# Eight-core attention block: P.V grouped into four visits of a unit, one ring of four PSUM banks, six buffered P pairs

## The diff under test

- P.V of a unit is no longer issued one step behind its scores, but in four visits of three steps each, after steps 3, 6, 9 and 11 (steps 0 to 2, 3 to 5, 6 to 8, 9 to 11). The row sums stand right beside such a visit.
- P has six buffers of a pair of tiles (both heads of a step). The first key block of a half is no longer exponentiated into the row-sum tile itself: the first addition adds two P pairs. GpSimd masks and adds both heads in one instruction (`cut`, `add`); in the first half it also makes one more masked copy, of the first triangle.
- The row-maximum chunks and all other jobs share one ring of four PSUM banks. The far chunk of a row comes first and its maximum is the starting value of the near one, so the joining operation goes.
- The other work of a unit is put at other steps. The output projection of a unit's first half moves into the unit itself.
- At the start the projection weights are loaded behind the first half of x, ahead of the rest. Rotation starts per projection and not per pair of them, and the bias product reads a broadcast column.
- A scratch area for DMA descriptors is set to 2048.

```diff
-P_BUFS = 4
+PAIRS = 6
+BANKS = 4
 def tiles_of_unit():
@@ -40,7 +41,24 @@
 TILES = tiles_of_unit()
 STEPS = len(TILES) // 2
-CHUNKS = [(h, t, lo) for h in range(2) for t in range(NT) for lo in range(0, P * (t + 1), HALF)]
+FAR = NT // 2
+CHUNKS = [(h, t, lo) for h in range(2)
+          for t, lo in ([(t, 0) for t in range(FAR, NT)] + [(t, 0) for t in range(FAR)] + [(t, HALF) for t in range(FAR, NT)])]
+def on_diagonal(n):
+    half, j, h = TILES[n]
+    return P * j >= HALF * half
+def adds_through(step):
+    unit, s = divmod(step, STEPS)
+    if step < 0:
+        return 0
+    done = [sum(TILES[2 * i][1] > 0 for i in range(k + 1)) for k in range(STEPS)]
+    return unit * done[-1] + done[s + int(TILES[2 * s][1] == 0)]
...
-FFN_AT = ((0, "ffs"), (2, "ffx"), (4, "ffk"), (7, "ffr"), (9, "ffv"))
-FFN_BESIDE = {NP - 3: 2, NP - 2: 3}
-MAX_COUNT = (0, 0, 1, 1, 3, 3, 1, 4, 4, 4, 3, 0)
+FFN_AT = ((0, "ffs"), (1, "ffx"), (4, "ffk"), (7, "ffr"), (8, "ffv"))
+FFN_BESIDE = {NP - 2: 2, NP - 1: 3}
+MAX_COUNT = (0, 0, 1, 4, 2, 3, 4, 2, 2, 4, 2, 0)
 assert sum(MAX_COUNT) == len(CHUNKS)
+def values(u, first, count):
+    return [("pv", dict(n=n, u=u)) for n in range(2 * first, 2 * first + 2 * count)]
...
-    at_step = {s: [] for s in range(STEPS)}
-    at_step[0] += v_steps[1:]
-    if u % 2 and u + 3 < NP:
-        at_step[4].append(("wvload", dict(u=u + 3)))
-        at_step[8].append(("wv", dict(u=u + 3)))
+    work = {s: [] for s in range(STEPS)}
+    late = {s: [] for s in range(STEPS)}
+    v_jobs = [("vproj", dict(k=2 * (u % 2) + k, u=u - u % 2 + 2)) for k in range(2)] if u - u % 2 + 2 < NP else []
+    if has_after_next:
+        for half, (first, second) in enumerate(((0, 1), (7, 8))):
+            work[first].append(("proj", dict(half=half, part=0, u=nnu)))
+            work[second] += [("proj", dict(half=half, part=1, u=nnu)), ("radd", dict(half=half, u=nnu))]
+        work[6].append(("hi", dict(half=0, u=nnu)))
+        work[6].append(("lo", dict(half=0, u=nnu)))
+        work[10].append(("hi", dict(half=1, u=nnu)))
+        work[11].append(("lo", dict(half=1, u=nnu)))
+    if has_third:
+        work[0].append(("wload", dict(u=u + 3)))
+        work[9].append(("whi", dict(u=u + 3)))
+        work[10].append(("wlo", dict(u=u + 3)))
     if u in FFN_BESIDE:
         for s, kind in FFN_AT:
-            at_step[s].append((kind, dict(f=FFN_BESIDE[u])))
+            work[s].append((kind, dict(f=FFN_BESIDE[u])))
+    work[2] += v_jobs[:1]
+    work[11] += v_jobs[1:]
+    if u % 2 and u + 3 < NP:
+        work[8].append(("wvload", dict(u=u + 3)))
+        work[11].append(("wv", dict(u=u + 3)))
     if has_prev:
-        at_step[1] += [("sum", dict(half=1, u=pu)), ("norm", dict(half=1, u=pu))]
-        for k, s in enumerate((4, 5, 9, 10)):
-            at_step[s].append(("oproj", dict(k=k, u=pu)))
+        for s, k in ((5, 2), (6, 3)):
+            work[s].append(("oproj", dict(k=k, u=pu)))
+        late[3] += [("sum", dict(half=1, u=pu)), ("norm", dict(half=1, u=pu))]
+    for s, k in ((9, 0), (10, 1)):
+        work[s].append(("oproj", dict(k=k, u=u)))
     if not has_next:
-        at_step[7] += [("sum", dict(half=0, u=u)), ("norm", dict(half=0, u=u))]
-        at_step[10] += [("oproj", dict(k=k, u=u)) for k in range(2)] + [("store", dict(k=k)) for k in range(2)]
-    if has_after_next:
-        for half, (first, second, added) in enumerate(((2, 3, 4), (5, 6, 7))):
-            at_step[first] += [("proj", dict(half=half, part=0, u=nnu))]
-            at_step[second] += [("proj", dict(half=half, part=1, u=nnu)), ("rope", dict(half=half, u=nnu))]
-            at_step[added] += [("radd", dict(half=half, u=nnu))]
-        at_step[5].insert(0, ("hi", dict(half=0, u=nnu)))
-        at_step[6].insert(0, ("lo", dict(half=0, u=nnu)))
-        at_step[10].append(("hi", dict(half=1, u=nnu)))
-    if has_third:
-        at_step[0].append(("wload", dict(u=u + 3)))
-        at_step[7].append(("whi", dict(u=u + 3)))
+        work[11] += [("store", dict(k=k)) for k in range(2)]
+    if has_next:
+        work[11].append(("mt", dict(u=nu)))
+    late[3] += values(u, 0, 3)
+    late[6] += values(u, 3, 3) + [("sum", dict(half=0, u=u)), ("norm", dict(half=0, u=u))]
+    late[9] += values(u, 6, 3)
+    late[11] += values(u, 9, 3)
     ev = []
     if has_next:
-        ev += [("operands", dict(u=nu))]
-    ev += v_steps[:1]
-    if has_prev:
-        ev += last_values(pu)
-        ev += [("sum", dict(half=0, u=pu)), ("norm", dict(half=0, u=pu))]
+        ev.append(("operands", dict(u=nu)))
     for s in range(STEPS):
-        qk = [("qk", dict(n=n, u=u)) for n in (2 * s, 2 * s + 1)]
-        pv = [("pv", dict(n=n, u=u)) for n in (2 * s - 2, 2 * s - 1)] if s else []
         count = MAX_COUNT[s] if has_next else 0
         maxima = [("max", dict(idx=sum(MAX_COUNT[:s]) + k, u=nu)) for k in range(count)]
-        places = (qk[:1], qk[1:], at_step[s], pv)
-        for place, work in enumerate(places):
-            ev += work
-            if place >= len(places) - count:
-                ev.append(maxima.pop(0))
-    if has_next:
-        ev.append(("mt", dict(u=nu)))
-    if has_third:
-        ev.append(("wlo", dict(u=u + 3)))
-    if has_after_next:
-        ev.append(("lo", dict(half=1, u=nnu)))
+        ev.append(("qk", dict(n=2 * s, u=u)))
+        ev += maxima[:1]
+        ev.append(("qk", dict(n=2 * s + 1, u=u)))
+        ev.append(("cut", dict(n=2 * s + 1, u=u)))
+        if s:
+            ev.append(("add", dict(n=2 * s - 1, u=u)))
+        elif has_prev:
+            ev.append(("add", dict(n=2 * STEPS - 1, u=pu)))
+        ev += maxima[1:2] + work[s] + maxima[2:] + late[s]
     return ev
-def last_values(u):
-    return [("pv", dict(n=n, u=u)) for n in (2 * STEPS - 2, 2 * STEPS - 1)]
...
-    ev = [("xload", dict(half=0)), ("xload", dict(half=1)), ("weights", {}), ("ln", dict(half=0)), ("ln", dict(half=1))]
-    ev += [("xt", dict(half=half, c=c)) for half in range(2) for c in range(CK)]
-    ev += weights_of(0) + [("wvload", dict(u=0)), ("wv", dict(u=0)), ("spread", {})]
-    ev += proj(0, 0) + [half_("rope", 0, 0), half_("radd", 0, 0), v(0), half_("hi", 0, 0), half_("lo", 0, 0)]
-    ev += proj(1, 0) + [half_("rope", 1, 0), half_("radd", 1, 0), v(1)] + weights_of(1) + [("ffs", dict(f=0)), ("ffx", dict(f=0))]
-    ev += [half_("hi", 1, 0), half_("lo", 1, 0), ("operands", dict(u=0))]
-    ev += [v(2), ("bo", {})] + proj(0, 1) + [half_("rope", 0, 1), half_("radd", 0, 1)]
-    ev += [("ffk", dict(f=0)), ("ffr", dict(f=0))] + mx(0, 6)
-    ev += [half_("hi", 0, 1), half_("lo", 0, 1), ("xb", {})]
-    ev += proj(1, 1)[:1] + mx(6, 8) + proj(1, 1)[1:] + [half_("rope", 1, 1), half_("radd", 1, 1)] + mx(8, 12)
+    ev = [("xload", dict(half=0)), ("wload", dict(u=0)), ("xload", dict(half=1)), ("turns", {}), ("wvload", dict(u=0)), ("weights", {})]
+    ev += [("stats", dict(half=0)), ("ln", dict(half=0))] + weights_of(0)[1:] + [("stats", dict(half=1))]
+    ev += [("xt", dict(half=0, c=c)) for c in range(CK)] + [("ln", dict(half=1))]
+    ev += proj(0, 0) + [half_("radd", 0, 0)] + [("xt", dict(half=1, c=c)) for c in range(CK)] + [("wv", dict(u=0))]
+    ev += [half_("hi", 0, 0), half_("lo", 0, 0)] + proj(1, 0) + [half_("radd", 1, 0)]
+    ev += weights_of(1) + [v(0), half_("hi", 1, 0), half_("lo", 1, 0), ("operands", dict(u=0)), ("spread", {}), ("ffs", dict(f=0)), ("ffx", dict(f=0))]
+    ev += [v(1), ("bo", {})] + proj(0, 1) + [half_("radd", 0, 1), ("ffk", dict(f=0)), ("ffr", dict(f=0)), v(2)]
+    ev += mx(0, 4) + [half_("hi", 0, 1), half_("lo", 0, 1), ("xb", {})] + mx(4, 6)
+    ev += proj(1, 1)[:1] + mx(6, 8) + proj(1, 1)[1:] + [half_("radd", 1, 1)] + mx(8, 12)
...
-          "ffr": "tanh_ready", "ffv": "ff_gated", "xt": "xt_ready", "mt": "mrow_copied", "bo": "bo_ready"}
+          "ffr": "tanh_ready", "ffv": "ff_gated", "max": "max_done", "xt": "xt_ready", "mt": "mrow_copied", "bo": "bo_ready"}
...
-            e.bank = before["g_ready"] % 2
-            e.bank_reader, e.bank_read = g_read[-2] if len(g_read) >= 2 else ("bo_ready", 0)
+            e.bank = before["g_ready"] % BANKS
+            e.bank_reader, e.bank_read = g_read[-BANKS] if len(g_read) >= BANKS else ("bo_ready", 0)
             reader = G_JOBS[kind]
-            g_read.append((reader, before[reader] + (2 * f["part"] + 2 if kind == "proj" else 1)))
+            g_read.append((reader, before[reader] + (2 if kind == "proj" else 1)))
         if kind == "qk":
-            half, j, h = TILES[e.n]
-            if j == 0:
-                e.acc_free = last_sum[half]
-            else:
-                e.p_slot = len(p_tiles) % P_BUFS
-                e.pv_free = p_tiles[-P_BUFS] if len(p_tiles) >= P_BUFS else 0
-                e.acc_taken = len(p_tiles) - P_BUFS + 1
-                p_tiles.append(before["qk_done"] + 1)
+            step = STEPS * e.u + e.n // 2
+            e.pv_free = 2 * (step - PAIRS) + 2
+            e.acc_taken = adds_through(step - PAIRS)
+        if kind == "add":
```

(179 more changed lines are left out.)

19 lines of the change are left out of this document (8 added, 11 removed).

## The computation

```python
xn = layernorm(x)                      # x: (8, 1024, 256) float32, one batch element a core
proj = xn @ W_in.T + b_in              # 16 heads, q, k, v of 64 each
q, k = rope(q), rope(k)
att = softmax(causal(q @ k.T / 8))
y = (att @ v).reshape(t, 1024) @ W_out.T + b_out
r = sigmoid(shifted_mix(xn, mu_r) @ W_r.T)
ffn = r * (square(relu(shifted_mix(xn, mu_k) @ W_k.T)) @ W_v.T)
out = x + y + ffn
```

## Where the time went without the edit

| what | value |
| --- | --- |
| time, median of 2 runs | 440.17 us (439.21 to 441.12) |
| the profiled execution's own time | 440.08 us |
| its span on the slowest core (core 2) | 438.4 us |
| TensorE matmul busy | 372.4 us (85%) |
| GpSimd busy | 259.4 us (59%) |
| VectorE busy | 241.3 us (55%) |
| ScalarE busy | 164.2 us (37%) |
| mean granted TensorE clock, core 2 | 0.961 |

### One profiled run, no edit

One profiled execution on the slowest core, in us unless ns is written; L12 is line 12 of the kernel. 1 busy time (PEld: TensorE's weight loads), 2 busy tenths in 40 slices (PEclk: granted clock), 3 DMA queues, 4 the chain that ended last, 5 costly groups with the idle time before them and its releaser, 6 DMA issues.

```text
span 438.4 us, 5983 instructions; the slowest of 8 cores (431.3 to 438.4 us)
## 1 busy us (share of the span) xinstructions
PE 372.4 (85%) x1672; PEld 229.9 (52%) x1672; DVE 241.3 (55%) x534; ACT 164.2 (37%) x317; POOL 259.4 (59%) x352
## 2 busy tenths in 40 slices
PE   0288468799979997899899979998999989989975
PEld 0267346575446644564566446645675635644442
DVE  4477277327744775278727762787477735551121
ACT  1423220343344333532353336323635263534411
POOL 4022910237785588457865785578567866675680
PEclk9999777899999999999999999999999999998996
DMA  7800930193018400850086008500840075000011
GB/s 201 219 24 17 233 89 0 31 206 78 1 25 202 111 1 13 182 121 0 1 181 157 2 0 185 128 1 7 188 99 0 0 169 121 1 2 1 0 49 48
DMA packets 17776, 33.89 MB, mean 77 GB/s; under 512 B 4176, under 2 KB 11344, under 8 KB 17744
## 3 DMA queue, kind: packets, MB, share of 16 engines
q1 hardware_dynamic: 17360, 32.47, 31.1%
q0 software_dynamic: 384, 1.05, 1.1%
HBM read 7.22 MB, written 1.05 MB: 19 GB/s over the span
## 4 chain that ended last, share of the span: by engine, by line
PE 48%; POOL 18%; issue 14%; DVE 6%; SPq 6%; ACT 4%; DMA 2%; POOLq 1%; ACTq 0%; DVEq 0%
POOL acc L893 13%; PE y_ps L523 9%; PE g_ps L452 7%; PE m_ps L483 6%; PE st_ps L507 6%; PE st_ps L508 5%; PE g_ps L542 4%; PE g_ps L531 4%; POOL p_sb L878 4%; PE g_ps L466 3%; SPq L937 3%; ACT p_sb L654 2%; POOL rope L869 2%; PE g_ps L559 1%; DMA w_raw<-wqk 1%
## 5 line engine op out<-in xcount | busy, mean ns | idle before, releaser
L893 POOL TENSOR_TENSOR acc<-acc,p_sb 128x512 f32<-128x512 f32 (+3 forms) x160 | 160.2, 1024 | 31.0 <-PE y_ps L523 24.3
L654 ACT ACTIVATE p_sb<-st_ps 128x512 f32<-128x512 f32 (+3 forms) x160 | 71.0, 468 | 150.7 <-PE st_ps L508 74.1
L483 PE MATMUL m_ps<-k,q 128*128 128x512 f32 (+1 forms) x192 | 81.4, 439 | 17.4 <-DVE row_max L807 9.9
L803 DVE CUSTOM_DVE_ANT_0 masked<-m_ps,mask_b 128x128 bf16<-128x128 f32 (+3 forms) x128 | 61.3, 487 | 44.9 <-PE m_ps L483 44.9
L507 PE MATMUL st_ps<-q,k 128*128 128x512 f32 (+1 forms) x192 | 70.3, 371 | 9.2 <-ACT p_sb L654 4.3
L483 PEld LDWEIGHTS m_ps<-k,q 128*128 128x128 f32 x192 | 36.9, 193 | 74.2 <-issue 28.2
L523 PE MATMUL y_ps<-p_sb,v 128*64 128x512 f32 (+3 forms) x320 | 68.2, 488 | 7.9 <-ACT p_sb L654 5.1
L508 PE MATMUL st_ps<-q,k 65*128 65x512 f32 (+1 forms) x192 | 66.1, 349 | 0.0
L878 POOL TENSOR_SCALAR_AFFINE_SELECT p_sb<-p_sb 128x128 f32<-128x128 f32 x112 | 36.1, 328 | 43.2 <-ACT p_sb L654 42.5
L807 DVE TENSOR_REDUCE row_max<-m_ps 128x1 f32<-128x512 f32 x64 | 44.1, 688 | 24.0 <-PE m_ps L483 23.0
L507 PEld LDWEIGHTS st_ps<-q,k 128*128 128x128 f32 x192 | 36.3, 189 | 35.1 <-issue 15.9
(11 more groups left out here) (81 smaller groups left out, 481.8 us busy)
## 6 DMA issues: line engine op xcount, KB each, us to landing
q<-parts SPq DMA_DIRECT2D x92, 128.0 KB, 2.4
k<-parts SPq DMA_DIRECT2D x92, 128.0 KB, 2.4
w_raw<-wqk SPq DMA_DIRECT2D x8, 256.0 KB, 2.6
out_acc<-x SPq DMA_DIRECT2D x2, 512.0 KB, 6.4
wo_sb<-wo SPq DMA_DIRECT2D x1, 1024.0 KB, 10.8
wv_raw<-wv SPq DMA_DIRECT2D x4, 256.0 KB, 4.1
out<-out_acc SPq DMA_DIRECT2D x4, 256.0 KB, 2.2
cos_sb<-cos_t SPq DMA_DIRECT2D x1, 512.0 KB, 8.0
```

What stands on the lines that cost most here:

```text
L483: mm(m[:, 0:width], q1[s][:, h, P * t:P * t + P], k1[s][:, h, lo:lo + width], start=True, stop=True)\
L654: A(probs(e), st_ps[e.n % 2][:, c0:HALF], ACT.Exp, scale=SCALE).then_inc(exp_done, 1)
L803: ins = nc.vector.tensor_tensor_reduce(out=masked[:, e.idx % 2, 0:width], in0=m_ps[e.idx % 2][:, 0:width], in1=mask_b[:, HALF - width:HALF ...
L893: tt(a, a, probs(e), ALU.add).then_inc(acc_done, 1)
```

## Forecast, written ahead of the run

It took TensorE as nearly full in the repeating units, GpSimd as second limit. Per unit, 2.6 + 1.0 from buffers, 2.4 from visits, less 1.0, net 5.0 us; times about 7.3 units 36; 440 - 36 - 3 (start) = 401 us, range 386 to 424.

## Timing with the edit

Run time went up by 2.0%.

The changed kernel is slower. Against the kernel before, run beside it on the same chips, the ratio is 1.0204 with a 95% interval of 1.0152 to 1.0256: 448.6 us against 440. That it is slower is clear of the noise; whether by more or less than 2% is not. (The plain median of its eleven runs is 455.59 us; eight of them had cores of one die or both at a lower clock, and such runs are left out of the ratio and of every time given here, also in the experiments.)

The account below looks back on a forecast made before the run.

Parts of the forecast that it names:

- GpSimd fits beside TensorE, so its lag costs nothing: In a repeating unit, GpSimd's work stays about the same, 32 to 34 of 47 us, and fits beside nearly full TensorE.
- An estimated 1.0 us a unit lost at the unit's end, for the row maxima and the last triangle: At a unit's end, the row maxima's transpose has less work behind it and the last visit awaits a triangle: 1.0 us lost.
- Deeper buffers, 3.6 us a unit: In each unit, six buffered pairs let ScalarE run ahead: 2.6 us of TensorE idling back, 1.0 us more of waiting inside matmuls.
- Ten fewer visits of P.V and row sums, 0.24 us each: In each unit, P.V and sums drop from 14 visits to 4, at 0.24 us a visit: 2.4 us saved.
- The start, 3 us: At the kernel's start, w_raw is loaded first and no longer ends last; layer normalisation does: 3 us saved.
- The strongest way to end slower (449 us): GpSimd still paces units; TensorE stalls for triangles and row maxima, over 1 us a unit more; slower by over 2%: 0.05.

## Afterwards

### Why the prediction was wrong

The main cause of the measured outcome is one wait count. The new row-sum matmul waits for every addition that stands ahead of it in the program's order, two of the next unit among them, and not for the ten of its own unit. TensorE, which takes its work in order, stopped for it once in each unit, 24.2 us in six units, and was then granted only half its clock (0.50) for some 3 us. With nothing but that count made exact, the kernel took 415.4 us where the change as written takes 448.6 and the kernel before 440: the whole loss, and the gain that it had hidden, hang on it.

The Trainium skill says of the clock that a matmul loop which waits again and again loses it again and again, and that the penalty is half of the time spent throttled (TensorE: Matmul & The Clock Gate, "HAM oscillation — how this bites in real kernels"). The traces agree on the first: 0.50 from 177 to 180 us behind the 4.8 us stop, and in the other units likewise. The second, put on the mean clock of the slowest core, gives 445.3 x (1 - 0.913) = 38.7 us after against 438.4 x (1 - 0.961) = 17.1 us before, an estimated 21.6 us more. The runs bear this out only as an upper bound. With TensorE kept busy by useless matmuls through the stops the same product was 436.4 x (1 - 0.951) = 21.4 us, so 17.3 us of it went, but the kernel was only about 8 us faster. A low clock costs nothing where TensorE idles: with each window of 1 us weighted by TensorE's busy share, the two runs lose an estimated 28.8 and 16.7 us, 12.1 us apart. The filling took 1.1 us more than the stops and another wait grew by 3.1 us, which leaves the 8 us that were measured.

Point by point:

- **GpSimd fits beside TensorE, so its lag costs nothing: this is the step that failed.** The prediction compared loads (GpSimd 32 to 34 us of a 47 us stretch) and looked at which buffers free which engine, but never at what the row sum waits for. That GpSimd fits was right, and more than right: it was busy 27.7 us in the same stretch after, and 233.4 us in the whole kernel where it had been 259.4, though its work had been put down as about the same. It did not matter, since TensorE was made to wait for additions that GpSimd could not have done yet.
- **An estimated 1.0 us a unit lost at the unit's end, for the row maxima and the last triangle: about right for the triangle, but incomplete.** In the changed kernel with the exact count TensorE waited 8.6 us in seven units for the last triangle, 1.2 us each, where the kernel before waited 2.4 us in all for triangles of P. It also waited 10.4 us in six units, 1.7 us each, for the operands of the next unit's first row-maximum chunk, which the prediction did not have at all. Moving that chunk one step later brought 409.1 us. No wait for the transposed row maxima shows.
- **Deeper buffers, 3.6 us a unit: the wait went, the number was not shown.** ScalarE's wait for additions in 158 to 345 us fell from 50.3 us to nothing, but with four pairs in place of six the time was 415.4 us, as with six. Six buffers were not needed; what going from four single tiles to four pairs is worth was not measured apart.
- **Ten fewer visits of P.V and row sums, 0.24 us each: the price held, the count did not.** P.V spread over eleven visits a unit cost 13.7 us, 0.24 us a visit net. But the prediction counted 14 visits in the kernel before. Its program order has 12, since both row sums stand right beside P.V there too. Eight fewer make 1.9 us a unit and not 2.4, or 3.5 us less in 7.3 units.
- **The start, 3 us: right in kind, too small.** The weights no longer come last: the first projection waited 2.1 us for the normalised first half of x and started at 13.97 us, where it had started at 22.85. Most of those 9 us held, as the units begin 6.8 us earlier by the first transfer of row maxima (77.1 against 83.9 us).
- **The strongest way to end slower (449 us):** the prediction's own rival hit the number (448.6 us), and it did have TensorE stall in a grouped visit. That is luck for the most part: it named triangles and row maxima as what is waited for, and left GpSimd as what paces the unit. The triangles cost 8.6 us in seven units with the exact count and without it, in a kernel at 415 us and in one at 448; the row sum made the difference.

With the exact count, 415.4 us lies inside the forecast range of 386 to 424 us, 14 us above the forecast 401. Of those, 6 came back with the moved chunk. The trace says where the rest lies: with the exact count the seven units from the first to the last transfer of row maxima (78.7 to 364.9 us) take 20.4 us less than before. About 6.6 us of that is the feed-forward block that moved out of them (a quarter of the 26.2 us of matmuls of all four blocks), so a unit gained 2.0 us where the prediction had added up 5.0. How much of the missing 3 us belongs to the deeper buffers was not taken apart further.

### What to carry to other kernels

When a helper turns "all that stands ahead of me in the list" into a semaphore count, a reordering changes what is waited for without touching the wait: for each wait on a lagging engine, write down the last producer really needed and compare the count. On an in-order engine, put ready work ahead of such a wait, and price a stop of TensorE with the half clock behind it (here 2.8 to 4.8 us of stop and some 3 us at half clock in each unit). A change in several parts that comes out slower isn't thereby bad: here one line hid 33 us.

### What the runs showed of the hardware that was not expected

A VectorE operation with two inputs in SBUF, the on-chip memory that the engines share, slowed GpSimd and was slowed itself. In the changed kernel the triangle takes 0.41 us by itself, but 1.39 us when it starts while VectorE's subtraction L757 runs. That subtraction takes 2.79 us when it starts just behind an addition of GpSimd, and 1.21 to 1.23 us in the four cases, all at the start of the kernel, where GpSimd does nothing. First all sixteen subtractions (shortest, median and longest in ns), then the timeline at the end of a unit, where TensorE waits 1.45 us for this triangle:

```profile
L757 DVE TENSOR_TENSOR parts<-rope,parts x16: 1209/2784/2884, 24.8 to 344.8; 128x1024 fp32r<-128x1024 f32 x16
```
```profile
158.12 1.83 POOL L881 TENSOR_TENSOR acc<-acc,p_sb 128x768 f32<-128x768 f32 x1
158.24 2.79 DVE L757 TENSOR_TENSOR parts<-rope,parts 128x1024 fp32r<-128x1024 f32 x1
159.90 1.39 POOL L859 TENSOR_SCALAR_AFFINE_SELECT p_sb<-p_sb 128x256 f32<-128x256 f32 x1
161.44 0.67 PE L518 MATMUL y_ps<-p_sb,v 128*64 128x128 f32 x4 [1.45 <-POOL p_sb L859]
...
163.97 0.41 POOL L859 TENSOR_SCALAR_AFFINE_SELECT p_sb<-p_sb 128x256 f32<-128x256 f32 x1
```

The Trainium skill names this (GPSIMD Engine Reference, "8. Key points"): the engine shares its SBUF interfaces with VectorE and contends with instructions of it that have two SBUF inputs. The trace agrees for this pair, 1.39 against 0.41 us. So about 1.0 us of this 1.45 us stop would come from the overlap, by the timeline alone; moving the subtraction was not tried, so it is not shown.

The clock also fell behind a much shorter stop. TensorE stood still from 160.0 to 161.4 us at that triangle, and the windows behind it show 0.67 from 163 and 0.50 from 164 us, with TensorE busy in both:

```profile
160.00:161.00 1.00, 0.00 (x0) 0.00 (x0) 1.00 (x1) 0.00 (x0) 1.00 (x1) 1.00 0.00 0
161.00:162.00 1.00, 0.56 (x4) 0.38 (x4) 0.03 (x1) 0.00 (x0) 0.86 (x2) 1.00 0.04 8
...
163.00:164.00 1.00, 1.00 (x5) 0.83 (x4) 0.00 (x0) 0.90 (x2) 0.97 (x2) 0.67 0.90 205
164.00:165.00 1.00, 1.00 (x4) 0.72 (x4) 0.00 (x0) 0.00 (x0) 0.86 (x2) 0.50 0.58 139
```
